# A gated cross-attention and feed-forward block on eight cores: one packed load per head, masks made on chip, ones multiplied in front, all PSUM banks open to every stage, new homes and new orders

## The edit

- Loads: per head one transfer of columns, windows of the taps and rows of x (head 0 in two: x, skips and gates first, then columns and taps); the windows are laid out in memory. Weights come after all heads, in one transfer each.
- identity and mirror are made on GpSimd; 26 matmuls of ones run before TensorE's first stage.
- PSUM is one tensor of eight banks; lists give the bank of every use, and await_bank waits for whoever held it last.
- Pairs get 4 homes (was 2), z 4 (was 2) and a layout of 9 terms, silu_g 4 (was 2), q_rows, xn_rows and y_cols 2.
- Sums: none on TensorE (was 5 blocks), 7 on GpSimd (was 11), 9 on VectorE (was 0).
- Other moves: statistics all on VectorE, ScalarE makes all q and two normalisations; skips of heads 1 to 3 added by GpSimd; rescales on VectorE 25 (was 28), down scalings on VectorE 19 (was 29); some of h's splits on VectorE.
- y is turned back and squared in halves.
- The order of all stages (PLACES) is new.

```diff
-PAIR_HOMES = 2
-PE_SUMS = {(0, 2), (0, 3), (1, 3), (2, 0), (3, 3)}
-POOL_SUMS = {(0, 0), (0, 1), (1, 0), (1, 1), (1, 2), (2, 1), (2, 2), (2, 3), (3, 0), (3, 1), (3, 2)}
-DVE_PAIRS = {(0, 1), (1, 1), (2, 0)}
+PAIR_HOMES = 4
+Z_HOMES = 4
+GATE_HOMES = 4
+ONES_RUNS = 26
+DVE_PAIRS = {(0, 0)}
+DVE_HALFPAIRS = {(0, 0), (0, 1)}
+DVE_SKIPS = {(0,)}
+ACT_Q = {(0,), (1,), (2,), (3,)}
+POOL_SUMS = {(1, 1), (1, 3), (2, 0), (2, 2), (2, 3), (3, 1), (3, 3)}
+CONV_BANKS = [2, 4, 2, 4, 2, 6, 4, 6, 0, 4, 2, 0, 2, 4, 0, 6]
+PAIR_BANKS = [2, 3, 4, 5, 0, 2, 7, 1, 6, 3, 4, 5, 0, 2, 1, 7, 6, 3, 1, 7, 6, 3]
+Y_BANKS = [4, 5, 0, 2]
...
-            load_columns(0)
-            load_rows(0)
-            load_taps(0)
-            sp.dma_start(mirrored[:, :], mirror).then_inc(mirror_in, 16)
...
+            sp.dma_start(loaded[:, 0, C_WIDE + L:WIDE], first).then_inc(first_in, 16)
+            sp.dma_start(loaded[:, 0, 0:C_WIDE + L], front).then_inc(front_in, 16)
+            for head in range(1, HEADS):
+                sp.dma_start(loaded[:, head, 0:C_WIDE + 2 * L], rest[:, head - 1, :]).then_inc(rest_in[head], 16)
             sp.dma_start(scales[:, :], all_scales).then_inc(scales_in, 16)
+            sp.dma_start(packed_gu[:, :], gu_packed).then_inc(gu_loaded, 16)
             sp.dma_start(packed_dn[:, :], dn_packed).then_inc(dn_loaded, 16)
...
+            def warm():
+                pe.wait_ge(ones_made, 1)
+                for _ in range(ONES_RUNS):
+                    pe.matmul(banks[:, ONES_BANK, 0:P], ones[:, :], ones[:, :], start=True, stop=True)
...
             def turn_block(head, n):
-                if (head, n) in PE_SUMS:
-                    terms = [(s, w) for s in range(SLOTS_Z) for w in range(2) if (s, w) != (SLOTS_Z - 1, 1)]
-                    for at, (s, w) in enumerate(terms):
-                        mm = pe.matmul(block, z[:, n % 2, w, s * HALF:s * HALF + HALF, :].rearrange("p c g -> p (c g)"),
-                                       ident[:, :], start=(at == 0), stop=(at == len(terms) - 1), is_transpose=True)
...
+                await_sum(pe, head, n)
+                pe.transpose(attended(head)[:, n * P:n * P + P], o_cols[:, head % 2, n, :],
+                             ident[:, :]).then_inc(block_turned, 1)
...
             def sum_terms(head, n):      # on VectorE
-                dve.tensor_reduce(o_cols[:, head % 2, n, :].rearrange("p (c g) -> p g c", g=2),
-                                  z[:, n % 2].rearrange("p w (s c) g -> p g c s w", s=SLOTS_Z), AX_XY,
-                                  ALU.add).then_inc(o_ready, 1)
+                dve.tensor_reduce(o_cols[:, head % 2, n, :].rearrange("p (g c) -> p g c", g=2),
+                                  z[:, m % Z_HOMES].rearrange("p g s c -> p g c s"), AX_X, ALU.add).then_inc(o_ready, 1)
...
+            def masks():
+                pool.memset(blank[:, :], 0.0).then_inc(masks_made, 1)
+                pool.wait_ge(masks_made, 1)
+                pool.affine_select(out=ident[:, :], in_=blank[:, :], pattern=[[-1, P]], compare_op=ALU.not_equal, fill=1.0,
+                                   base=0, channel_multiplier=1).then_inc(masks_made, 1)
+                pool.affine_select(out=mirrored[:, :], in_=blank[:, :], pattern=[[1, P]], compare_op=ALU.not_equal,
+                                   fill=1.0, base=1 - P, channel_multiplier=1).then_inc(masks_made, 1)
```

More of the change, by code:

```diff
@@ new lines @@
+DVE_LOW = {(0, 9), (1, 8)}
+CONV_BANKS = [2, 4, 2, 4, 2, 6, 4, 6, 0, 4, 2, 0, 2, 4, 0, 6]
+PAIR_BANKS = [2, 3, 4, 5, 0, 2, 7, 1, 6, 3, 4, 5, 0, 2, 1, 7, 6, 3, 1, 7, 6, 3]
+Y_BANKS = [4, 5, 0, 2]
+TURNED_BANKS = [6, 4, 2, 0]
+Q_BANKS = [0, 1, 2, 6]
+X_BANKS = [6, 2, 4, 5]
+ATTENTION_BANKS = [0, 6, 1, 6]
+PEAKS_BANK = 7
+ONES_BANK = 7
+PLACES = {
+    "stats": [0, 22, 34, 44],
+    "scalars": [1, 26, 36, 83],
+    "make_q": [2, 37, 59, 110],
+    "squares": [[3, 21], [17, 49], [41, 69], [81, 108]],
+    "halfpairs": [[4, 5], [35, 20], [31, 33], [52, 86]],
+    "turn_q": [6, 40, 79, 119],
+    "take_q": [7, 55, 88, 121],
+    "add_skip": [8, 28, 66, 104],
+    "pairs": [[9, 15], [39, 16], [54, 48], [42, 68]],
+    "conv": [[[10], [14, 18], [19, 23, 24], [32, 43, 45, 46]], [[50], [53, 57], [58, 61, 70], [72, 77, 80, 84]],
+        [[87], [91, 92], [94, 99, 100], [101, 111, 114, 117]], [[122], [123, 128], [133, 135, 137], [146, 155, 167,
+        179]]],
+    "zero": 11,
+    "skip_tile": [12, 30, 63],
+    "weigh": [[13, 29, 38, 56], [60, 62, 82, 89], [90, 106, 107, 129], [130, 150, 162, 189]],
+    "sum": [[25, 51, 47, 65], [71, 93, 96, 98], [116, 147, 154, 172], [181, 185, 192, 201]],
+    "turn_block": [[27, 64, 73, 76], [97, 102, 103, 109], [184, 187, 195, 196], [199, 202, 209, 213]],
+    "weight_peaks": 67,
+    "tanh": 74,
+    "step_ratios": 75,
+    "add_attention": [78, 112, 203, 216],
+    "square2": [85, 118, 211, 226],
+    "norm_scalars": [95, 124, 228, 243],
+    "peaks_turn": 105,
+    "widen_peaks": 113,
+    "gate_bits": [115, 143, 153, 176, 214, 245],
+    "normalise": [120, 125, 230, 248],
+    "peaks_back": 126,
+    "turn_x": [127, 132, 238, 255],
+    "take_peaks": 131,
+    "x_high": [134, 139, 252, 258],
+    "gate_values": [136, 149, 174, 191, 218, 249],
+    "x_low": [138, 140, 257, 270],
+    "gate_up": [[[141, 148, 157, 165], [145, 152, 163, 193], [158, 169, 190, 215], [161, 168, 183, 219], [175, 194,
[4 rows of a table added]
+    "step_last": 142,
+    "rescale": [[[144, 156, 160], [151, 159, 171], [164, 182, 198], [166, 173, 188], [177, 206, 220], [186, 207, 237],
[3 rows of a table added]
+    "silu": [[170, 200, 221, 225, 265, 267, 281, 292, 308, 310, 338], [343, 347, 357, 373, 376, 395, 417, 441, 460,
+        495, 504]],
+    "make_h": [[178, 210, 231, 244, 275, 279, 290, 296, 312, 314, 339], [346, 360, 362, 375, 385, 422, 434, 455, 465,
+        497, 507]],
+    "h_high": [[224, 247, 263, 271, 277, 282, 294, 302, 317, 333, 352], [358, 366, 381, 384, 397, 438, 444, 470, 476,
+        499, 510]],
+    "h_low": [[250, 259, 266, 278, 283, 286, 306, 311, 334, 344, 355], [363, 377, 393, 394, 419, 443, 464, 477, 494,
+        508, 513]],
+    "down_bits": [299, 367, 407],
+    "down_values": [342, 380, 418],
+    "down": [[[348, 361, 379, 402, 428, 445, 456, 466, 475, 484, 509], [353, 378, 392, 416, 432, 451, 461, 472, 481,
+        498, 514]], [[365, 389, 408, 421, 448, 468, 479, 492, 505, 516, 526], [364, 405, 426, 435, 446, 471, 482, 493,
+        512, 521, 529]]],
+    "scale_down": [[[349, 371, 386, 403, 430, 447, 459, 467, 483, 490], [370, 383, 410, 424, 442, 453, 463, 473, 488,
+        500]], [[374, 390, 412, 423, 449, 469, 486, 501, 506, 525], [396, 414, 429, 440, 454, 474, 491, 502, 520,
+        528]]],
+    "silu_table": 420,
+    "take_y": [[511, 515], [535, 536]],
+    "turn_y": [[517, 522], [527, 532], [539, 540], [537, 542]],
+    "square_y": [[518, 523], [530, 533], [543, 545], [541, 548]],
+    "y_first": [519, 531, 544, 546],
+    "y_scalars": [524, 534, 547, 551],
+    "finish": [538, 549, 550, 552],
@@ L142 @@
[L142 to L169, removed]
+def turns(stage, kept=lambda what: True):
+    return {what: n + 1 for n, what in enumerate([what for _, _, s, what in PLAN if s == stage and kept(what)])}
@@ new lines @@
+STEPS = turns("gate_up", lambda what: what[2] < LB - 1)
+PAIRED = {what[:2]: n for what, n in turns("gate_up", lambda what: what[2] == LB - 1).items()}
+SCALED = turns("rescale", lambda what: what not in DVE_RESCALES)
+DVE_SCALED = turns("rescale", lambda what: what in DVE_RESCALES)
+SQUARED = [turns("squares", lambda what: (what in POOL_SQUARES) == pool) for pool in (False, True)]
+MULTIPLIED = [turns("pairs", lambda what: (what in DVE_PAIRS) == dve) for dve in (False, True)]
+HALF_MULTIPLIED = [turns("halfpairs", lambda what: (what in DVE_HALFPAIRS) == dve) for dve in (False, True)]
@@ new lines @@
+HIGHS = [turns("h_high", lambda what: what in on) for on in (ACT_HIGH, POOL_HIGH, DVE_HIGH)]
+LOWS = [turns("h_low", lambda what: (what in DVE_LOW) == dve) for dve in (False, True)]
+DOWNS = turns("down")
+DOWN_SCALED = [turns("scale_down", lambda what: (what in ACT_DOWN) == act) for act in (False, True)]
+TAKEN = [turns("take_y", lambda what: (what in ACT_TAKES) == act) for act in (False, True)]
+TURNED_Y = turns("turn_y")
+SQUARED_Y = turns("square_y")
+FIRST_Y = turns("y_first")
+Y_SCALED = turns("y_scalars")
@@ new lines @@
+FINISHED = turns("finish")
+SKIP_TILES = turns("skip_tile")
+BANK_USES = {"conv": lambda head, n, b: ("conv", head * LB + n, CONV_BANKS, 2) if b == 0 else None,
+             "gate_up": lambda p, u, k: ("pair", p * IC + u, PAIR_BANKS, 1) if k == 0 else None,
+             "turn_q": lambda head: ("q", head, Q_BANKS, 1),
+             "turn_x": lambda head: ("x", head, X_BANKS, 1),
+             "turn_block": lambda head, n: ("attention", head, ATTENTION_BANKS, 1) if n == 0 else None,
+             "down": lambda p, j, c: ("y", 2 * p + j, Y_BANKS, 1) if c == 0 else None,
```

(177 more changed lines are left out.)

662 lines of the change are left out of this document (283 added, 379 removed), and 14 rows, old and new, of the table PLACES.

## The computation

```python
def xattn(k, v, q, ssm_kernel, D):             # k = v = ctx, q = layernorm(x); (16, 256, 512), heads of 8 rows
    kv = einsum('bhil,bhjl->bijhl', k, v)      # products of all pairs of a head's 8 rows
    y = irfft(rfft(kv, 2 * L) * rfft(ssm_kernel, 2 * L))[..., :L]    # causal convolution along L = 512
    out = y + kv * D
    return einsum('bijhl,bhil->bjhl', out, q)

def ffn(x):                                    # weights: 4 bit values times a scale per 128 inputs
    gate, up = split(einsum('bsh,oh->bso', x, w_gu))     # 512 -> 2 x 1408
    y = einsum('bsi,hi->bsh', silu(gate) * up, w_down)   # 1408 -> 512
    return y / sqrt(mean(y * y, -1) + 1e-6)

x = x + tanh(g_xattn[0]) * xattn(ctx, ctx, layernorm(x), ssm_kernel, D)
x = x + tanh(g_ffn[0]) * ffn(layernorm(x))
```

## Baseline

| what | before |
|---|---|
| time, median of 3 runs | 142.87 us (142.86 to 143.32) |
| span of the profiled execution, slowest core | 140.7 us (cores 136.4 to 140.7) |
| PE busy | 116.8 us, 83% |
| DVE busy | 115.1 us, 82% |
| ACT busy | 74.3 us, 53% |
| POOL busy | 84.0 us, 60% |
| DMA | 7.19 MB, nearly all in the first fifth of the span |
| chain that ended last | PE 37%, POOL 4%, DVE 4%, ACT 2% of the span |

### Its profile

One profiled execution on the slowest core, in us unless ns is written; L12 is line 12 of the kernel. 1 busy time (PEld: TensorE's weight loads), 2 busy tenths in 40 slices (PEclk: granted clock), 3 DMA queues, 4 the chain that ended last, 5 costly groups with the idle time before them and its releaser, 6 DMA issues. The chain is left out here.

```text
span 140.7 us, 2406 instructions; the slowest of 8 cores (136.4 to 140.7 us)
## 1 busy us (share of the span) xinstructions
PE 116.8 (83%) x794; PEld 94.2 (67%) x794; DVE 115.1 (82%) x222; ACT 74.3 (53%) x186; POOL 84.0 (60%) x121
## 2 busy tenths in 40 slices
PE   0049799499997999899779999999999999999520
PEld 0037576378765687677559978877888888887310
DVE  0686859986899999999797798989879896898922
ACT  4255365710252331116238968897795779898230
POOL 6666499619999598898896155046334340456550
PEclk9999999959999999999999999999999999999995
DMA  4789999600000000000000000000000000000033
GB/s 105 176 195 225 281 267 216 235 6 2 5 0 2 0 0 2 0 5 0 0 0 0 5 0 2 0 5 0 0 0 0 5 2 0 5 0 0 37 112 149
DMA packets 3467, 7.19 MB, mean 51 GB/s; under 512 B 768, under 2 KB 1024, under 8 KB 3328
## 3 DMA queue, kind: packets, MB, share of 16 engines
q1 hardware_dynamic: 3456, 7.05, 19.0%
HBM read 6.00 MB, written 1.05 MB: 50 GB/s over the span
## 5 line engine op out<-in xcount | busy, mean ns | idle before, releaser
L451 PE MATMUL conv_b<-pair,t_in 128*128 128x288 f32 x96 | 28.1, 434 | 0.6 <-DVE z L900 0.6
L451 PE MATMUL conv_a<-pair,t_in 128*128 128x288 f32 x64 | 19.4, 443 | 10.2 <-DVE t_in L829 9.1
L483 PE MATMUL gate_up<-xn_cols,w_gu 128*128 128x256 f16 x192 | 27.7, 273 | 0.0
L749 POOL TENSOR_TENSOR pool_sums<-z 128x512 f32<-128x512 f32 x11 | 17.4, 1580 | 8.5 <-DVE z L900 8.0
L483 PE MATMUL conv_b<-xn_cols,w_gu 128*128 128x256 f16 x160 | 22.2, 272 | 0.3
L451 PEld LDWEIGHTS conv_b<-pair,t_in 128*128 128x128 f32 x96 | 18.6, 206 | 5.4 <-DVE z L900 0.8
L603 ACT ACTIVATE gate_up<-gate_up,step_scale 128x256 f32<-128x256 f32 x42 | 16.9, 450 | 9.8 <-PE gate_up L483 9.7
L451 PEld LDWEIGHTS conv_a<-pair,t_in 128*128 128x128 f32 x64 | 12.2, 201 | 14.5 <-DMA ident<-identity 9.0
L776 POOL CAST h<-silu_g 128x256 f16<-128x256 f32 x20 | 8.2, 409 | 22.1 <-DVE silu_g L952 22.0
L483 PEld LDWEIGHTS gate_up<-xn_cols,w_gu 128*128 128x128 fp8e5 x192 | 18.8, 98 | 2.9
L784 POOL TENSOR_TENSOR h<-silu_g,h 128x256 f16<-128x256 f32 x22 | 15.3, 693 | 9.1 <-ACT h L610 7.6
(11 more groups left out here) (128 smaller groups left out, 215.1 us busy)
## 6 DMA issues: line engine op xcount, KB each, us to landing
c_cols<-ctx SPq DMA_DIRECT2D x4, 384.0 KB, 7.9
packed_gu<-gu_packed SPq DMA_DIRECT2D x1, 1152.0 KB, 11.4
x_in<-x SPq DMA_DIRECT2D x4, 256.0 KB, 8.8
t_in<-taps SPq DMA_DIRECT2D x4, 256.0 KB, 10.0
out<-x_in SPq DMA_DIRECT2D x4, 256.0 KB, 2.6
packed_dn<-dn_packed SPq DMA_DIRECT2D x1, 704.0 KB, 13.7
packed_gu<-gu_packed SPq DMA_DIRECT2D x1, 256.0 KB, 10.1
mirrored<-mirror SPq DMA_DIRECT2D x1, 64.0 KB, 5.7
```

The source lines that it names most:

```text
L451: mm = pe.matmul(conv_home(n)[:, half, 0:PAIRS], t_in[:, head, (n - b) * P:(n - b + 1) * P], pair32[:, head % PAIR_HOMES, 2 * b + half, :] ...
L483: mm = pe.matmul(bank[:, up * COLS:up * COLS + COLS], w, xn_cols[:, part, k, rows], start=(k == 0 and up == 0 and part == 0), stop=(up == ...
L749: pool.tensor_tensor(pool_sums[:, :, :, :], terms[:, :, 0:pairs_of, :, 0], terms[:, :, 0:pairs_of, :, 1], ALU.add).then_inc(pool_added, 1)
```

## Timing with the edit

Change in run time: -4.3%.

The kernel after the change takes 135.9 us (median, 135.6 to 136.3) against 142.9 us before: a ratio of 0.957 with a 95% interval of 0.947 to 0.966. The slowest core's span went from 140.7 to 134.1 us, the median core's from 137.6 to 132.6 us. In some executions of any of these kernels some cores run at a mean granted clock near 0.83 and take longer; they are left out of the comparisons.

What follows compares the result with a forecast made beforehand. TensorE was taken to bound most of the kernel: 142.9 - 4.5 (transposes) - 2.5 (start) - 1.5 (homes and banks) + 2 (reductions) = 136.4 us, between 131.5 and 141.5, with chance 0.88 for faster.

Steps and rivals of the forecast that it cites:

- TensorE bounds, and 40 transposes fewer are worth 4.5 us: TensorE bounds most of the kernel; five blocks' 45 transposes become five single ones, about 4.5 us less work.
- The start, 2.5 us net: Before first weighing: ones and x loaded first start weighing near 12 us, less a later first convolution; 2.5 us gained.
- Ones in front: Multiplications of ones before TensorE's first matmuls, which ran slowly after an idle TensorE, give back 1 to 2 us.
- The first convolution: At the start, head 0's taps and columns land together, so it may start up to 1 us later.
- Four homes and free banks, 1.5 us: Four homes for z and free banks shorten waits on the sums, gaining 1.5 us.
- Reductions of 1.3 us, 2 us given back: Nine added VectorE reductions cost 1.3 us each, 12 us in all; about as much leaves VectorE; 2 us net loss.
- The tail unchanged: The kernel's end was left unchanged in the sum, though split squares there might save 1 us.
- The way to the other side: Reductions hit full VectorE, TensorE waits for weighed banks, ScalarE falls behind; 145 us; chance of slower 0.08.
- mostly later: Pairs, skips, three rescales and ten down scalings leave VectorE, about matching the reductions' 12 us, but mostly later in the kernel.

## Afterwards

### Why the total was right and the main step was wrong

The prediction said 136.4 us and 135.9 us was measured, but its largest term was wrong and others made up for it. That the total came within 0.5 us is luck.

**The main cause.** VectorE's work, not TensorE's, sets the pace until about 80 us, and both engines are nearly full after that. Two measures show it: the median core, which is the median of the cores' spans, and in it the stretch between VectorE's first weighing and TensorE's last matmul of down, 114.6 us before and 111.1 us after. With 4.1 us of products added to VectorE in the attention stage of the new kernel, that stretch grew by 3.6 us and the median core's span by 4.0 us. With 4.4 us of transposes added to TensorE before 75 us, the stretch grew by 0.3 us and the span not at all. With 4.4 us of matmuls added to TensorE in the late stage, the stretch grew by 4.3 us.

The change leaves VectorE's total as it was (115.1 to 114.4 us) and takes idle time out of its lane: in that stretch 10.4 us before and 3.1 us after. Of the median core's gain of 5.0 us, 3.5 us are this shorter stretch and 1.5 us the earlier start. On one core whose granted clock reads 1.00 throughout (the clean core), the room for the reductions in the attention stage is seen in three places. Pair products left VectorE (7.7 us of them before, 1.5 us after). Preparation of weights moved to later (16.7 us of it lay before the 66th us in the old kernel, 7.5 us in the new). And its 27 instructions together fell from 20.2 to 16.0 us, probably as fewer of them ran beside GpSimd. In the late stage ten down scalings of 0.69 us went to ScalarE.

With only those scalings given back the new kernel took 142.3 us, nearly the time of before. They are no gain by themselves: handed over alone in the old kernel, they made it about 2% slower (1.006 to 1.041 of before), with VectorE idle for 11 of 40 us, in part waiting for ScalarE. What gains is the handover together with the rest of the change. Which part of the rest it needs, the order, the homes or the banks, no run shows.

**TensorE bounds, and 40 transposes fewer are worth 4.5 us: wrong, the step that failed.** With the 40 transposes put back alone, the kernel took 136.2 instead of 135.9 us, and the median core what it took without them. A full TensorE from 100 to 128 us was read as the bound of the whole, while from 35 to 55 us, in the stage the transposes stood in, VectorE was busy for 19.07 of 20 us and TensorE for 18.75: two lanes nearly full, and the price was taken from the less full one.

**The start, 2.5 us net: too high.** Measured were 1.5 us: the first weighing began at 13.1 us instead of 14.6 us in the median of the eight cores, not near 12 us. Ones in front were to give 1 to 2 us and are worth about 1 us in the new kernel (136.9 us without them, the first weighing 1.3 us later) and nothing in the old one (0.999), where TensorE then waited for the first weighing, on one core 5.7 us. The first convolution was to start up to 1 us later and started 2.4 us later (median 11.7 instead of 9.2 us), in part because the scalar of the first query waited on GpSimd for constants that VectorE set behind the pairs. With these set first the weighing began 0.9 us earlier and the kernel took 135.0 us.

**Four homes and free banks, 1.5 us: not settled.** No run took them away alone. TensorE's waits for sums on GpSimd, 4.8 us on the clean core before, are gone after, but it waits as long for VectorE (6.2 us), and most of its waits in that stage were shown to have slack.

**Reductions of 1.3 us, 2 us given back: mis-sized.** One takes 2.14 us, nine take 19.2 us and not 12 us. The estimate was drawn from reductions of 44 and 88 neighbouring f16 elements; these read f32 terms that lie 64 elements apart. In the old kernel, with its order and two homes, five of them in place of TensorE's sums made the median core 10.6 us slower. In the new one they are paid by the work that left the stage or the engine, as above, and the 2 us given back are not a cost that any run shows.

**The tail unchanged: right.** From the last down matmul to the end the median core took 8.3 us before and 8.2 us after.

**The way to the other side** named the true mechanism, reductions in the stage where VectorE is full. Its price of 145 us was avoided by the work taken off VectorE, which the prediction called "mostly later", counting 2 us lost in all. Its other half, ScalarE falling behind with ten more scalings, is what happened when they were handed over alone in the old kernel.

The Trainium skill's page "Perfetto Trace Analysis", in "Optimizing Scalar/DVE Operations", says that offloading some work to ScalarE may make sense if VectorE is saturated. Where VectorE was busy for 38.7 of 40 us in the late stage the runs agree (the handover was worth 6.8 us). In the old kernel VectorE had 5 us of room in the same 40, so it was not saturated there, and the handover cost 4.0 us.

### What to carry to other kernels

Where two engines are both over 90% busy, don't price a change by the work that it takes off the one in view. Add a few microseconds of useless work to each in each stage, and divide what the kernel loses by what was added. These slopes say who sets the pace: here 0.1 for TensorE in the attention stage, 0.9 for VectorE there and 1.0 for TensorE late. Take them over a stretch that leaves out the start, as the start differed by 2.4 us between cores of one execution. A handover between engines has no price of its own; it is worth the work that can then stand in the room it makes.

### What the runs showed of the hardware

VectorE's f32 reduction of 1152 inputs, over terms that lie 64 elements apart, took 2.14 us (1.86 ns each). In the old layout, with terms 128 elements or more apart, 1280 inputs took 2.33 us (1.82 ns each). A product of 512 elements from PSUM took 0.68 us (1.33 ns each).

VectorE's products of two operands in SBUF slow down beside GpSimd: 0.49 us for two with GpSimd idle, 2.12 us with a GpSimd product of 1.92 us under way. In the old kernel the same shape took 0.8 us once and 1.6 to 1.9 us otherwise. The unpacking of 512 int32 weights with one SBUF input shows it too: 0.47 to 1.7 us in the old kernel, where the longest on the clean core ran beside a GpSimd product (46.8 to 48.5 us against 46.6 to 48.2 us), and 0.45 to 0.51 us in the new one. The Trainium skill's page "SBUF — State Buffer", in "SBUF: two separate sides", says that the two engines share one pair of ports as an exclusive lock, held for a whole instruction, also for a VectorE operation with two SBUF inputs when the GpSimd operation reads SBUF. The trace agrees: the pair of products ended 0.15 us after GpSimd's (9.73 and 9.58 us).

After 3.24 us without work TensorE's granted clock was at half (1.2 GHz) from 12 to 16 us, and the first 24 matmuls took 8.5 us; on a core that had stood idle for 1.2 us it read 1.00, and the same 24 took 6.0 us. On two cores that had stood idle for 2.2 and 2.8 us it read 0.69 and 0.66 in that stretch. The first weighing began 2.4 us later on the core that had been idle for 3.24 us than on the one idle for 1.2 us, and its span was 2.3 us longer.

The reading alone can mislead. On the slowest core of the old kernel it was 1.00 from 9.0 to 11.5 us, while the first four matmuls took 2.26 us; four equal ones later took 1.14 us.
